# Taking the transposes of the normalised rows from the DMA queue instead of from TensorE, for groups 2 to 7

**Profiler page.** The page is one execution under the profiler, slowest core; times in us unless marked ns, Lnnn a source line. Parts: engine busy times, 40 slices in busy tenths (PEclk is TensorE's granted clock), DMA queues, the critical chain, the costliest instruction groups (busy, mean ns, idle before and its releaser), DMA issues.

```text
span 1074.2 us, 19991 instructions
## 1 busy us (share of the span) xinstructions
PE 1056.6 (98%) x7393; PEld 710.9 (66%) x7393; DVE 745.5 (69%) x1150; ACT 429.0 (40%) x522; POOL 86.6 (8%) x81
## 2 busy tenths in 40 slices
PE   7999999999999999999999999999999999999998
PEld 4666666666666666666666666676666666666665
DVE  6999588578579579669668768777754554544546
ACT  5665433443443343343443343447323222222221
POOL 2223001001001002002002001020000000000001
PEclk9999999999999999999999999998999999999999
DMA  9000000000000000000000000005000000000001
GB/s 318 6 0 0 1 1 0 0 0 0 0 0 0 0 0 0 0 0 0 0 0 0 0 1 1 0 1 197 1 1 20 20 0 20 20 0 20 20 0 41
DMA packets 14506, 18.44 MB, mean 17 GB/s; under 512 B 1360, under 2 KB 13968, under 8 KB 14096
## 3 DMA queue, kind: packets, MB, share of 16 engines
q1 hardware_dynamic: 13584, 17.80, 4.8%
q10 hardware_dynamic: 896, 0.30, 0.1%
HBM read 13.87 MB, written 4.23 MB: 17 GB/s over the span
## 4 chain that ended last, share of the span: by engine, by line
PE 89%; DVE 6%; issue 3%; ACT 1%; POOL 0%; DMA 0%; DVEq 0%; ACTq 0%; POOLq 0%
PE sc L462 28%; PE sc L667 15%; PE acc L474 9%; PE acc L476 9%; PE acc L478 9%; PE acc L686 5%; PE acc L687 5%; PE acc L684 5%; PE sc L449 2%; DVE htot L1052 1%; DVE zbuf L980 1%; DVE ph L997 1%; DVE pl L999 1%; PE sc L435 0%; DMA xres<-in_L_attn_x_dram 0%
## 5 line engine op out<-in xcount | busy, mean ns | idle before, releaser
L768 ACT ACTIVATE zbuf<-zbuf 128x1024 f32<-128x1024 f32 x128 | 135.3, 1057 | 337.5 <-DVE zbuf L980 337.5
L474 PE MATMUL acc<-vmat,ph 128*128 (+1 forms) x976 | 265.9, 272 | 2.3 <-DVE pl L999 2.3
L476 PE MATMUL acc<-vmat,ph 128*128 (+1 forms) x976 | 266.9, 273 | 0.0
L478 PE MATMUL acc<-vmat,pl 128*128 (+1 forms) x976 | 265.2, 272 | 0.0
L980 DVE TENSOR_TENSOR zbuf<-sc,lw 128x1024 f32<-128x1024 f32 x128 | 156.6, 1224 | 148.1 <-PE sc L462 147.4
L999 DVE TENSOR_TENSOR pl<-ebuf,ph 128x1024 f16<-128x1024 f32 x124 | 170.1, 1372 | 4.3
L870 ACT ACTIVATE ebuf<-sc,b1sel 128x512 f32<-128x512 f32 x128 | 80.9, 684 | 210.0 <-PE sc L667 210.0
L462 PE MATMUL sc<-xtTh,xnTh 128*128 (+1 forms) x512 | 152.2, 379 | 3.9 <-DVE xtTh L972 2.3
L462 PE MATMUL sc<-xtTl,xnTh 128*128 (+1 forms) x512 | 152.3, 379 | 0.0
L462 PE MATMUL sc<-xtTh,xnTl 128*128 (+1 forms) x512 | 152.2, 379 | 0.0
L1315 DVE CAST ph<-ebuf 128x1024 f16<-128x1024 f32 x62 | 43.0, 694 | 142.4 <-PE acc L687 142.3
(11 more groups left out here) (209 smaller groups left out, 1079.9 us busy)
## 6 DMA issues: line engine op xcount, KB each, us to landing
lw<-in_L_ffn_w_dram SPq DMA_DIRECT2D x16, 256.0 KB, 5.4
xres<-in_L_attn_x_dram SPq DMA_DIRECT2D x7, 512.0 KB, 7.1
out_dram<-xres SPq DMA_DIRECT2D x7, 512.0 KB, 2.9
lw<-lflat SPq DMA_DIRECT2D x1, 1792.0 KB, 14.8
lw<-lflat SPq DMA_DIRECT2D x1, 1232.0 KB, 10.1
xn_f<-in_L_ffn_b_dram SPq DMA_DIRECT2D x1, 1024.0 KB, 9.6
lw<-lflat SPq DMA_DIRECT2D x1, 1008.0 KB, 4.8
out_dram<-xres SPq DMA_DIRECT2D x4, 128.0 KB, 1.7
```

The lines of the kernel that those rows point to most:

```text
L474: pe.matmul(acc[:, t, 0:D + 1], ph[:, u, s * IB + t * P:s * IB + (t + 1) * P], vtile(jt, 0, D + 1), start=(start and s == 0), stop=False)
L476: pe.matmul(acc[:, t, 0:D], ph[:, u, s * IB + t * P:s * IB + (t + 1) * P], vtile(jt, VLO, D), start=False, stop=False)
L478: mm = pe.matmul(acc[:, t, 0:D + 1], pl[:, u, s * IB + t * P:s * IB + (t + 1) * P], vtile(jt, 0, D + 1), start=False, stop=(stop and s == 1))
L768: act.activation(zbuf[:, u], zbuf[:, u], ACT.Tanh).then_inc(tanh_ok, 1)
```

**Old kernel.**

- time, median of 3 runs: 1077.79 us (1076.16 to 1077.87)
- profiled execution: its own time / its span: 1076.02 us / 1074.2 us
- TensorE busy over the span: 98%
- VectorE / ScalarE / GpSimd busy over the span: 69% / 40% / 8%
- granted TensorE clock, mean: 0.996
- share of the chain that ended last: PE / DVE / issue: 89% / 6% / 3%

**Reference program.**

```python
# x: (1, 4096, 256) f32
def attention(x, W, b):                     # called with the layer-normalised x
    x_tran = x @ W + b                      # 256 x 256
    weights = einsum('bsd,btd->bst', x_tran, x)          # 4096 x 4096
    weights = exp(tanh(weights * lw))       # lw = 1 / (|i - j| + 1e-7), 0 on the diagonal
    weights = weights * (1 - eye)
    weights = weights / (sum(weights, -1) + 1e-7)
    return weights @ x

x = x + layernorm(attention(layernorm(x), W, b))
x = x + layernorm(moe_ffn(layernorm(x), ...))            # 8 experts, top 2, routed by the mean row
```

**Change tried.** SyncE now issues the transposes of groups 2 to 7. For each group it waits until ScalarE has rounded the group (`vh_ok`), issues four DMA transposes of 128 x 256 fp16 from `vmat` into `xnTh`, waits for GpSimd's residual (`vl_ok`) and issues four more into `xnTl`. The landings are counted on two semaphores, one for even and one for odd groups, and SyncE waits for the landing of group g-2 before it issues group g. TensorE's `block0_step` no longer calls `transposes(g)` for these groups; it waits for all eight landings before the scores against the new keys. ScalarE's `copy_xnT` is made for group 1 alone. Groups 0 and 1 stay as they were. A loop over g becomes a loop over pairs, so that the semaphore can alternate.

```diff
--- before.py
+++ after.py
@@ -198,6 +198,7 @@
         tp_ok = sem("tp_ok")
         tp_hi = sem("tp_hi")
         tp_lo = sem("tp_lo")
+        xnT_in = [sem(f"xnT_in{u}") for u in range(2)]
         xt_ok = sem("xt_ok")
         xt_hi = sem("xt_hi")
         xt_lo = sem("xt_lo")
@@ -320,6 +321,18 @@
             load_lw(1, LWCUT[1], LWCUT[2])
             load_lw(2, 0, LWCUT[0])
 
+            def xn_transposes(g, landed):
+
+                for part, lo in enumerate((0, VLO)):
+                    sp.wait_ge((vh_ok, vl_ok)[part], g + 1)
+                    for t in range(TB):
+                        sp.dma_start_transpose(bass.AP((xnTh, xnTl)[part], g * BLK + t * P, [[NB * BLK, P], [IB, KD], [1, P]]),
+                                               vtile(TB * g + t, lo, D)).then_inc(landed, 16)
+            for g in range(2, NB):
+                if g >= 4:
+                    sp.wait_ge(xnT_in[g % 2], 32 * TB * (g // 2 - 1))
+                xn_transposes(g, xnT_in[g % 2])
+
 
             for e in range(TOP):
                 sp.wait_ge(route_ok, e + 1)
@@ -438,13 +451,14 @@
 
             def xt_product(g):
 
-                pe.wait_ge(tp_hi, g + 1)
-                if not isinstance(g, int) or g > 0:
+                if isinstance(g, int) and g == 0:
+                    pe.wait_ge(tp_hi, 1)
+                else:
                     pe.wait_ge(z_ok, 2 * g)
                 for m in range(KD):
                     for i, (wp, xp) in enumerate(((Wh, xnTh), (Wl, xnTh), (Wh, xnTl))):
-                        if m == 0 and i == 2:
-                            pe.wait_ge(tp_lo, g + 1)
+                        if isinstance(g, int) and g == 0 and m == 0 and i == 2:
+                            pe.wait_ge(tp_lo, 1)
                         for k in range(KD):
                             mm = pe.matmul(sc[:, 1, m, :], wp[:, k, m * P:(m + 1) * P], tr(xp, g, k, 0, IB),
                                            start=(i == 0 and k == 0), stop=(i == 2 and k == KD - 1))
@@ -481,15 +495,15 @@
                         mm.then_inc(acc_done, 1)
                 mm.then_inc(pv_ok, 1)
 
-            def block0_step(g, first=False):
-
+            def block0_step(g, u=0, m=0, first=False):
+
+                pe.wait_ge(z_ok, 2 * g - 1)
                 if first:
-                    pe.wait_ge(z_ok, 1)
+                    pe.wait_ge(tp_hi, 2)
+                    pe.wait_ge(tp_lo, 2)
                 else:
-                    transposes(g)
                     pv(0, 2 * g - 3, 1)
-                pe.wait_ge(tp_hi, g + 1)
-                pe.wait_ge(tp_lo, g + 1)
+                    pe.wait_ge(xnT_in[u], 32 * TB * m)
                 scores(0, g, 0, wait_z=False)
                 xt_product(g)
                 pv(0, 2 * g - 2, 0, start=first, fresh=first)
@@ -522,8 +536,9 @@
             scores(0, 0, 1, wait_z=False)
             transposes(1)
             block0_step(1, first=True)
-            with pe.Fori(2, NB) as g:
-                block0_step(g)
+            with pe.Fori(1, NB // 2) as m:
+                for u in range(2):
+                    block0_step(2 * m + u, u, m)
             pv(0, NP - 3, 1)
             pe.wait_ge(xt_hi, KD * NB)
             pe.wait_ge(xt_lo, KD * NB)
@@ -801,8 +816,8 @@
 
             def block0_step(g, v, first=False, last=False):
 
-                copy_xnT(g)
                 if first:
+                    copy_xnT(g)
                     softexp(0, 0, fresh=True)
                 softexp(2 * g - 1, 1, fresh=first)
                 if first:
```

**After the run.** Change in run time: +1.3%.

The kernel became slower: 1091.49 us median (1089.90 to 1091.59, 4 runs) against 1077.76 us (1076.16 to 1077.87, 4 runs). The ratio is 1.0133 with a 95% interval of 1.0121 to 1.0145, or 13.7 us more.

A forecast was written before the change was run, and what follows sets the result against it. Block 0 was taken as bound by TensorE, VectorE right behind. Removing 6.3 us of transposes, less what VectorE holds back in the middle steps, with landings in time, gives 4 to 6 us less: 1073.5 us, range 1069 to 1091.

The forecast's parts named there:

- Which engine limits: Block 0: TensorE binds at 10.00 of 10 us, VectorE right behind at 9.6 to 9.8 us.
- What removing the work is worth: TensorE in block 0: 16 transposes a step go, about 1.05 us each step; 4 to 6 us less in sum.
- a part for VectorE: Block 0's middle steps: VectorE's some 13.3 us of work doesn't shrink, so they keep 0.6 to 1.05 us each.
- The step that failed: SyncE's queue: eight transposes have 8.5 us; at up to about 0.8 us each plus 2 us landing, in time.
- The rival sentence: SyncE's queue: about 1.7 us or more per transpose, TensorE waits 1 to 3 us a step, near 1090 us; slower 0.32.
- The cost of being late: Block 0's loop from rounding to next rounding spans two steps; each us too late costs about half a us a step.
- rival case: Same as the rival sentence: eight transposes need 14 us or more, TensorE waits in each of six steps; slower 0.32.

**Why the prediction was wrong.**

**The main cause.** A DMA transpose of 128 x 256 fp16 holds SyncE's queue for 1.25 us (one of 128 x 128 for 1.23 us), and the next starts about 1.28 us after it. A group needs eight in a row, and the last lands 2.4 us after the start of its issue. From the end of the rounding in ScalarE's copy to the last landing that makes 11.5 us, where the kernel before left 8.5 us from that copy to the group's first use by TensorE once its own transposes are gone. In groups 2, 4 and 6 TensorE stood 12.7 us in all for the landing, and ran slower for a few us after each stop. With only the rounded half by DMA, four transposes a group instead of eight, every such wait was gone (1075.66 us); doubling their number at the same bytes made it 43.6 us of waits and 1129.65 us; plain copies of the same bytes behind the same waits (from the keys of group 1, so that only the time has a meaning), at 0.62 us an issue, took 1072.21 us and left a wait of 1.0 us in one group.

**Which engine limits: right for the kernel before, not for the one without the transposes.** The prediction took block 0 as bound by TensorE, with VectorE close behind at some 13.3 us of its own work a step. In the kernel before TensorE's step is 13.95 us throughout, and VectorE's is 13.35 us in the first steps (its weightings at 41.71, 55.06 and 68.41 us), where it has work waiting. The prediction then expected VectorE to hold TensorE back once the transposes were gone. With plain copies in their place TensorE's step was 13.06 us while VectorE's stayed at 13.35 us: VectorE fell behind by 0.3 us a step, and TensorE went on at its own pace through these steps.

**What removing the work is worth: right in size, by other terms.** The prediction priced the transposes at their busy time, 1.05 us a step and 6.3 us in all, and took off a part for VectorE, which left 4 to 6 us. The kernel before shows that busy time is too high a price:

```profile
61.77 1.06 PE L435 MATMUL sc<-ident,vmat 128*128 128x128 f16 x16
...
62.66 0.27 PE L474 MATMUL acc<-vmat,ph 128*128 x1
```

The matmul behind the 16 transposes starts 0.89 us after the first of them and not 1.06 us, because consecutive matmuls overlap. Over the six groups these differences are 0.97, 0.89, 0.89, 0.89, 0.90 and 0.90 us, 5.4 us together. With plain copies in their place the kernel was 4.0 us faster by the ratio: 5.4 us, less 1.1 us for group 2, whose copies still landed late (1.0 us of it waiting), and 0.3 us for two gaps of 0.12 and 0.16 us ahead of groups 6 and 7, which were not traced. So the size came out by luck in part: a price 0.9 us too high, and a hold by VectorE that did not come, stood against each other.

**The step that failed: the landing was taken to be in time.** The prediction said that with up to about 0.8 us each in the queue and about 2 us for the last landing the transposes fit into 8.5 us. No row of the kernel before priced a DMA transpose, and 0.8 us was the price at which the sum just closes, not one that a row supported. It measured 1.28 us, so that the eighth issue starts 9.0 us after the first, past the room even before its landing. The rival sentence had this mechanism and nearly its time (1090 us), but as the less likely case; a queue at 1.7 us was not even needed for it.

**The cost of being late: right in kind, short in size.** The prediction said that each us too late costs about half a us a step, since the loop from one rounding to the next spans two steps; its rival case put 1 to 3 us of waiting into each step. The loop does span two: from one late group's rounding to the next late group's it is 92.42 - 61.15 = 31.27 us, 15.6 us a step, with one stop in each such pair. But TensorE stands 3.7 to 5.4 us in every second step, which is more than the 3.0 us by which 11.5 exceeds 8.5: it arrives at the group 7.9 us after the rounding (6.2 us in group 2). Against two steps of 13.06 us the pair loses 5.1 us, 3.65 us of it standing and 1.5 us slower matmuls, so 2.6 us a step instead of 1.5. While TensorE stands, VectorE and ScalarE go on with the next group, whose transposes then have more room: group 3's last issue starts at 52.94 us and lands at 55.4 us, and TensorE first needs it at 56.92 us.

**What the prediction left out: the clock.** The 12 matmuls behind each stop took 4.62, 4.08 and 5.30 us instead of 2.59, and the 12 after the last 2.80: 6.4 us together. Some 0.17 us of each stop's share is not the clock, since the 12 take 2.76 us behind a wait with the clock at full. With TensorE kept busy on idle transposes ahead of the wait, the clock held in two of three places and the kernel took 1086.45 us, about 4 to 5 us less.

**The sum.** 12.7 us of standing and 6.4 us of slower matmuls behind the stops, less the 5.4 us that the removed transposes had held TensorE, make 13.7 us, the difference measured. The range ended at 1091.0 us, half a us under the result: its upper end had the late landing without the clock.

A page of the Trainium skill bears on the price. "Advanced Engine Details and Errata", section "X-Bar Transpose (TRN2)", says that on trn2 transpose DMAs are as fast as regular ones. For a few large transfers no run here tests that. For 64 KB pieces the traces disagree: 1.25 us against 0.62 us an issue, 2.4 against 2.0 us to landing. The Trainium skill's "DMA: Bandwidth & Descriptors", section "Rules for kernel authors", advises to coalesce small transfers. The two runs with 8 and 16 issues a group agree, since the same bytes in twice the number took the time from 1091 to 1130 us.

**What to carry to other kernels.**

When an operation moves to a DMA queue, price the issue per instruction before thinking of bytes. Multiply by the number of issues ahead of the last, add one landing counted from the start of the last, and compare with the room between the last producer and the first consumer. Where no row has the price, find the price at which the sum tips (here 0.8 to 0.9 us) and do not take it as the likely one. Price work that is taken out of a pipelined engine from start to start in its timeline, and not by its busy time (here 0.89 against 1.06 us). When an engine that is always busy is to wait a few us, add its slower clock behind the stop, which here was nearly half as much again as the stop itself.

**What the runs showed of the hardware.**

- A DMA transpose issued from SyncE, SBUF to SBUF, fp16: 1.25 us in the queue for 128 x 256 and 1.23 us for 128 x 128; 2.4 us from the start of the issue to the landing for either. A plain 64 KB copy: 0.62 and 2.0 us.
- The three stops of TensorE (12.7 us) cost nearly half as much again in the matmuls behind them: 6.4 us more for the same matmuls, of which some 5.9 us are the clock. The granted clock was 0.53 in the stretches of 4 and 6 us behind the first and the third, 1.2 GHz for most of that time.
- Sixteen transposes of 128 x 128 on TensorE are busy for 1.06 us and hold back the next matmul for 0.89 us.
- A late hand-over can show up in every second step only, because the engines that feed the next one run on during the stop.
